# A prologue rebuilt: weights on ScalarE, the second half image normalised early, first queries on two DMA queues

## The diff under test

- The weights of q, k and v are copied out of PSUM, scaled and rounded by ScalarE, and their low parts are made by GpSimd. Both were VectorE's. ScalarE zeroes qd_l.
- The other weights are transposed, scaled and split inside the first step, on TensorE, ScalarE and GpSimd; their biases are added near its end. The last five small loads are issued after the spread of v.
- The second half is transposed, normalised and transposed back in the prologue, in the banks p_c, and its q and k come earlier in the first step. The first image has its own input tile x_first.
- The queries of half 0 are spread by two queues: SyncE issues two of the four high parts and three of the four low parts, GpSimd the others.
- For the first image xn_l waits for xn_h only, and ScalarE writes xn after it. VectorE makes both low key blocks of half 0.
- The residual of half 0 moves to the end of GpSimd's first step, that of half 1 into its second step.

```diff
 # SyncE
+            def spread_first_q(h):
+                sp.wait_ge(q_high, h.n())
+                for j in range(2):
...
             def prologue(loop):
+                load_x(loop.half(2))
                 sp.wait_ge(q_zero_set[0], 2)
-                spread_q(loop.half(0))
+                spread_first_q(loop.half(0))
                 sp.wait_ge(v_const_set, 5)
                 spread_v(loop.half(0))
+                load_late()
 # GpSimd
+            def spread_first_q(h):
+                pool.wait_ge(q_zero_set[0], 2)
+                pool.wait_ge(q_high, h.n())
+                for j in range(2, QUADS):
+                    head_pair = slice(32 * j, 32 * j + 32)
+                    pool.dma_start(qd_h[head_pair, h.par, j, :].bitcast(F32), q_h[head_pair, :].bitcast(F32)
+                                   ).then_inc(first_q_high_dma[j - 2], 16)
...
             def prologue(loop):
                 rstd1_of(loop.half(0))
+                qkv_weights_low()
+                pool.wait_ge(w_ready, 1)
+                set_sum_columns(0)
+                set_sum_columns(1)
+                pool.wait_ge(v_const_set, 5)
+                rstd1_of(loop.half(1))
+                spread_first_q(loop.half(0))
                 pool.memset(qd_h[:, 1].bitcast(F32), 0.0).then_inc(q_zero_set[1], 1)
                 pool.memset(qd_l[:, 1].bitcast(F32), 0.0).then_inc(q_zero_set[1], 1)
-                k_low_block(loop.half(0))
-                rstd1_of(loop.half(1))
-                pool.wait_ge(ob_kept, 1)
-                residual(loop.half(0))
 # TensorE
             def prologue(loop):
                 a = loop.half(0)
                 pe.wait_ge(ident_set, 2)
                 a_transpose(a)
-                load_qkv_weights()
+                load_qkv_weights(loop.half(1))
                 a_back(a)
                 pe.wait_ge(w_ready, 1)
                 a_q(a)
                 a_k(a)
+                a_back(loop.half(1))
                 a_v(a)
-                load_weights()
-                a_transpose(loop.half(1))
-                load_biases()
                 pe.wait_ge(const_ready, 4)
...
                 b_score(b, 0)
+                if not with_c:
+                    a_q(a)
...
                 b_scoreT(b, 0)
                 if not with_c:
-                    a_back(a)
+                    a_k(a)
...
                 b_scoreT(b, 2)
+                if not with_c:
+                    load_weights()
                 if with_next:
                     a_transpose(next_a)
...
+                if not with_c:
+                    load_biases()
                 b_attn(b, 3)
 # ScalarE
+            def load_weights():
+                act.wait_ge(wT_ready, 2)
+                act.activation(wT[:, 3:7, :], p_c[0][:], ACT.Copy)
+                act.activation(wT[:, 7:10, :], p_c[1][:, 0:3 * C], ACT.Copy).then_inc(wT_kept, 1)
+                act.wait_ge(wT_kept, 2)
+                act.activation(w_full[:, O_, :], wT[:, 3, :], ACT.Copy)
+                act.activation(w_full[:, F1_:F1_ + 2, :], wT[:, 4:6, :], ACT.Copy, scale=col(G2))
+                act.activation(w_full[:, F2_:F2_ + 2, :], wT[:, 6:8, :], ACT.Copy).then_inc(w_scaled, 1)
+                act.wait_ge(w_scaled, 2)
+                act.activation(wh[:, 2:7], w_full[:, 2:7], ACT.Copy).then_inc(w_high, 1)
...
                 act.activation(table_sink[:, 2:3], ident[:, 0:1], ACT.Exp)
-                a_xn(a)
+                act.activation(qd_l[:, 0], ident[:, 0:1].unsqueeze(2).to_broadcast([128, QUADS, HALF]), ACT.Copy, scale=0.0
+                               ).then_inc(q_zero_set[0], 1)
+                load_qkv_weights()
+                first_xn(a)
...
                 a_v(a)
+                first_xn(loop.half(1))
...
                 b_exp(b, 2)
+                if not with_c:
+                    load_weights()
 # VectorE
             def prologue(loop):
-                a = loop.half(0)
+                a, other = loop.half(0), loop.half(1)
+                head_columns()
                 a_stats(a)
                 a_aggregate(a)
-                load_qkv_weights()
                 a_norm(a)
+                a_stats(other)
+                a_aggregate(other)
                 load_qkv_biases()
-                head_columns()
                 a_xn(a)
+                a_norm(other)
                 a_q(a)
                 a_k(a)
-                a_k_low_block(a)
-                load_weights()
-                a_stats(loop.half(1))
-                a_aggregate(loop.half(1))
-                load_biases()
+                a_k_low_block(a, 0)
+                a_k_low_block(a, 1)
+                a_xn(other)
```

More of the change, by code:

```diff
@@ L107, in follows, with first_image, second @@
         return not isinstance(self.loop.i, int) or 2 * self.loop.i + self.c - back >= 0
+    def first_image(self):
+        return not self.follows(2)
+    def second(self):
+        return self.follows(1) and not self.follows(2)
 class Part(Half):
@@ L261, in build @@
         pool_waits, pe_waits, dve_waits = sem("pool_waits"), sem("pe_waits"), sem("dve_waits")
-        QKV_W_LOADS, W_LOADS = 4, 17
+        Q_HIGH_ELSEWHERE, Q_LOW_ELSEWHERE = 2, 1
+        QKV_W_LOADS, W_LOADS, W_LATE_LOADS = 4, 12, 5
         def col(k, n=1, rows=128):
@@ L278, in c_banks, with x_of, x_landed, norm_banks @@
             return p_a if h.early else p_c
+        def x_of(h):
+            return (x_first if h.first_image() else x_in)[:, h.par, :]
+        def x_landed(h):
+            return (x_first_dma[h.par], 16) if h.first_image() else (x_dma[h.par], h.of_parity(2, times=16))
+        def norm_banks(h):
+            return p_c if h.second() else p_a
         def images(eng, prologue, step_even, step_odd, epilogue):
@@ L339, in _, with load_late @@
             with nc.allow_non_contiguous_dma(reason="biases and gains, one element per partition"):
-                for k, v, n in ((OUTB, out_b, 1), (G2, ln2_g, 1), (B2, ln2_b, 1), (FC1B, fc1_b, 2), (FC2B, fc2_b, 1),
-                                (BO, bo, 1)):
+                for k, v, n in ((OUTB, out_b, 1), (G2, ln2_g, 1), (B2, ln2_b, 1), (FC1B, fc1_b, 2)):
                     load(col(k, n), column(v, n))
-                load(col(BQ, rows=E), column(bq))
-            load(kv_bias[:, 0:E], bass.AP(bk.tensor, 0, [[0, 128], [1, E]]))
-            load(kv_bias[:, E:2 * E], bass.AP(bv.tensor, 0, [[0, 128], [1, E]]))
+            def load_late():
+                with nc.allow_non_contiguous_dma(reason="biases, one element per partition"):
+                    load(col(FC2B), column(fc2_b), w_late_dma)
+                    load(col(BO), column(bo), w_late_dma)
+                    load(col(BQ, rows=E), column(bq), w_late_dma)
+                load(kv_bias[:, 0:E], bass.AP(bk.tensor, 0, [[0, 128], [1, E]]), w_late_dma)
+                load(kv_bias[:, E:2 * E], bass.AP(bv.tensor, 0, [[0, 128], [1, E]]), w_late_dma)
+            def spread_first_q(h):
+                sp.wait_ge(q_high, h.n())
+                for j in range(2):
+                    head_pair = slice(32 * j, 32 * j + 32)
+                    sp.dma_start(qd_h[head_pair, h.par, j, :].bitcast(F32), q_h[head_pair, :].bitcast(F32)
+                                 ).then_inc(q_high_dma, 16)
+                sp.wait_ge(q_low, h.n())
+                for j in range(3):
+                    head_pair = slice(32 * j, 32 * j + 32)
+                    sp.dma_start(qd_l[head_pair, h.par, j, :].bitcast(F32), q_l[head_pair, :].bitcast(F32)
+                                 ).then_inc(q_low_dma, 16)
             def spread_q(h):
@@ L380, in prologue @@
             def prologue(loop):
+                load_x(loop.half(2))
                 sp.wait_ge(q_zero_set[0], 2)
-                spread_q(loop.half(0))
+                spread_first_q(loop.half(0))
                 sp.wait_ge(v_const_set, 5)
                 spread_v(loop.half(0))
+                load_late()
                 sp.wait_ge(q_zero_set[1], 2)
             def step_even(loop, more, c):
-                if more:
+                if more and c:
                     load_x(loop.half(2))
@@ L420, in _, with set_sum_columns @@
             pool.wait_ge(v_const_set, 1)
-            for a in range(2):
-                for s in range(2):
+            def set_sum_columns(s):
+                for a in range(2):
                     pool.memset(vd[64 * a:64 * a + 64, s, :, a, DH, :], 1.0).then_inc(v_const_set, 1)
-            pool.wait_ge(v_const_set, 5)
             def waited():
@@ L436, in residual @@
                 for v in range(2):
-                    last = pool.tensor_scalar(in_windows(x_res[:, h.par, :], v), in_rows(x_in[:, h.par, :], v),
+                    last = pool.tensor_scalar(in_windows(x_res[:, h.par, :], v), in_rows(x_of(h), v),
                                               out_b2[:, 0:1], None, ALU.add)
@@ L494, in step @@
                     rstd2_of(c)
+                if with_c and not with_tail:
+                    residual(b)
```

(85 more changed lines are left out.)

78 lines of the change are left out of this document (31 added, 47 removed).

## What the kernel has to compute

```python
# block 1: windows of 8x8 tokens, 8 heads of 16
normed = _layernorm(win, ln1_g, ln1_b)
q, k, v = heads(jnp.split(normed @ in_w.T + in_b, 3, axis=-1))
attn = jax.nn.softmax(einsum('bhsd,bhtd->bhst', q, k) / sqrt(dh), axis=-1)
win = win + einsum('bhst,bhtd->bhsd', attn, v) @ out_w.T + out_b
y = win                                     # back to rows
y = y + silu(_layernorm(y, ln2_g, ln2_b) @ fc1_w.T + fc1_b) @ fc2_w.T + fc2_b
# block 2, N = 1024 pixels, E = 64
q, k, v = wq @ y + bq, wk @ y + bk, wv @ y + bv
out = wo @ ((q k^T / N) v) + bo + y
```

## Baseline

| | before |
|---|---|
| time, median of 3 runs | 371.89 us (371.31 to 372.36) |
| profiled execution: time, span | 372.43 us, 370.6 us |
| TensorE busy | 345.2 us (93%) |
| VectorE, ScalarE, GpSimd busy | 290.8 us (78%), 239.6 us (65%), 167.6 us (45%) |
| busy before the first scores (0 to 20.80 us): TensorE, VectorE, ScalarE, GpSimd | 11.36, 12.63, 6.09, 10.04 us |
| first scores of half 0, 1, 2, 3 start at | 20.80, 37.45, 55.45, 75.00 us |
| TensorE busy in a 22 us stretch of the middle (84 to 106 us) | 21.94 us |
| qd_h<-q_h, one transfer, from issue to landing | 2.0 us, SyncE's queue |

### One profiled run, no edit

The page is one execution under the profiler, slowest core; times in us unless marked ns, Lnnn a source line. Parts: engine busy times, 40 slices in busy tenths (PEclk is TensorE's granted clock), DMA queues, the critical chain, the costliest instruction groups (busy, mean ns, idle before and its releaser), DMA issues.

```text
span 370.6 us, 9790 instructions
## 1 busy us (share of the span) xinstructions
PE 345.2 (93%) x3349; PEld 294.3 (79%) x3349; DVE 290.8 (78%) x862; ACT 239.6 (65%) x438; POOL 167.6 (45%) x176
## 2 busy tenths in 40 slices
PE   3679999999999999999999999999999999999754
PEld 2567788888888888888888888888888888888543
DVE  7388879898788888798788878798788878686552
ACT  1425667684968667684968667685958577665530
POOL 6363063636446534636446434635446434441520
PEclk9999999999999999999999999999999999999985
DMA  4133131312223031312123031312222130300001
GB/s 131 29 93 74 43 85 33 77 40 58 63 78 85 19 95 57 78 35 69 65 66 83 21 92 57 82 32 72 70 64 78 27 86 31 81 9 28 30 1 57
DMA packets 31714, 21.98 MB, mean 59 GB/s; under 512 B 22416, under 2 KB 23504, under 8 KB 31696
## 3 DMA queue, kind: packets, MB, share of 16 engines
q1 hardware_dynamic: 31696, 21.75, 21.4%
HBM read 4.95 MB, written 4.19 MB: 25 GB/s over the span
## 4 chain that ended last, share of the span: by engine, by line
PE 74%; issue 4%; DVE 4%; ACT 2%; POOL 1%; DVEq 0%; POOLq 0%; ACTq 0%
PE p_scoreT L634 12%; PE p_c L530 11%; PE p_score L612 9%; PE p_attn L653 8%; PE p_a L530 6%; PE p_a L594 4%; PE p_scoreT L638 4%; PE p_c L711 4%; PE p_d L530 3%; DVE xn_tok L1108 3%; PE p_c L682 2%; PE p_a L578 2%; PE p_c L669 2%; PE p_a L568 2%; PE p_c L688 2%
## 5 line engine op out<-in xcount | busy, mean ns | idle before, releaser
L466 POOL TENSOR_TENSOR hid_l<-hid,hid_h 128x512 fp32r<-128x512 f32 x30 | 40.4, 1368 | 42.1 <-ACT hid_h L948 40.4
L612 PE MATMUL p_score<-kd_h,qd_h 128*128 128x128 f32 (+1 forms) x512 | 55.8, 251 | 0.8 <-DVE row_max L1161 0.8
L1161 DVE TENSOR_REDUCE row_max<-p_score 128x8 f32<-128x512 f32 x64 | 44.0, 687 | 13.6 <-PE p_score L612 13.6
L612 PEld LDWEIGHTS p_score<-kd_h,qd_h 128*128 128x128 f32 (+1 forms) x512 | 49.9, 163 | 5.8 <-DVE row_max L1161 2.4
L914 ACT ACTIVATE probs<-p_scoreT 128x512 f32<-128x512 f32 x64 | 38.6, 604 | 23.4 <-PE p_scoreT L638 23.2
L471 POOL TENSOR_TENSOR y_l<-y,y_h 128x512 fp32r<-128x512 f32 (+1 forms) x17 | 20.7, 1217 | 68.0 <-ACT y_h L928 68.0
L653 PEld LDWEIGHTS p_attn<-vd,probs 128*64 128x64 f32 x1024 | 36.2, 140 | 17.9 <-issue 9.6
L653 PE MATMUL p_attn<-vd,probs 128*64 128x34 f32 x1024 | 45.4, 244 | 2.7 <-ACT probs L914 2.7
L458 POOL TENSOR_SCALAR kd_l<-k_l,head_a 128x512 fp32r<-128x512 f32 x16 | 26.7, 1672 | 39.5 <-DVE k_l L1143 24.1
L634 PE MATMUL p_scoreT<-qd_h,kd_h 128*128 128x256 f32 x128 | 39.3, 307 | 0.0
L450 POOL TENSOR_TENSOR rstd<-rstd,minus_half 128x4 f32<-128x4 f32 (+1 forms) x33 | 35.5, 1076 | 2.7
(11 more groups left out here) (182 smaller groups left out, 880.9 us busy)
## 6 DMA issues: line engine op xcount, KB each, us to landing
x_in<-in_x SPq DMA_DIRECT2D x16, 256.0 KB, 2.7
qd_h<-q_h SPq DMA_DIRECT2D x64, 64.0 KB, 2.0
qd_l<-q_l SPq DMA_DIRECT2D x64, 64.0 KB, 2.0
vd<-v_tok SPq DMA_DIRECT2D x64, 64.0 KB, 2.2
out<-out_sb SPq DMA_DIRECT2D x16, 256.0 KB, 2.0
fc_rows<-in_L_conv_fc_w SPq DMA_DIRECT2D x2, 128.0 KB, 2.7
in_w_rows<-in_L_conv_in_w SPq DMA_DIRECT2D x1, 192.0 KB, 2.6
out_w_rows<-in_L_conv_out_w SPq DMA_DIRECT2D x1, 64.0 KB, 2.5
```

The costliest lines, as they stand in the source:

```text
L466: pool.tensor_tensor(hid_l[:, t], hid[:, t], hid_h[:, t].bitcast(F32), ALU.subtract).then_inc(hid_low[t], 1)
L612: last = pe.matmul(p_score[0:rows, 2 * KEYS * j:2 * KEYS * (j + 1)], qd_h[:, h.par, j, 2 * KEYS * p:2 * KEYS * p + rows], kd_h[:, h.par, 2 ...
L1161: dve.tensor_reduce(row_max[:, p % 2], p_score[:].rearrange("row (h k) -> row h k", h=HEADS), AXIS_X, ALU.max).then_inc(max_ready[p], 1)
```

## A guess before measuring

The prediction took TensorE, 93% busy, to bound the running kernel, and the change to act only on the first 37 us. Sum: 371.9 - 2.6 (first scores) - 0.5 (first step) = 368.8 us, range 366.9 to 370.8.

## On the chip

Run time went up by 0.8%.

The changed kernel takes 375.09 us (median of 13 runs, 374.0 to 377.83), beside 372.36 us for the kernel before in the same sessions: ratio 1.008, 95% interval 1.0056 to 1.0104. It is slower by about 3 us. Forecast were 368.8 us and "faster".

What follows compares the result with a forecast made beforehand.

Steps and rivals of the forecast that it cites:

- The first step: First step, 16.65 us before: about 1.5 us saved in TensorE's waits, about 1.0 us paid for weights, net 0.5 us gained.
- The first scores: Start of the first score matmul, 20.80 us before: about 18.2 us forecast, a gain of 2.6 us.
- GpSimd's queue: Query delivery before the first scores: an allowance, backed by no row, moving their start from 17.5 to about 18.2 us.
- ScalarE's weight copies: First step: some 3 us ahead of the last exponential (1.33 us spare); with TensorE's 1.3 us weight products, cost about 1.0 us.
- the later halves: Half images after the first 37 us: bound by TensorE, left alone by the change.
- The 22 us: Time the prediction gave for a later half image, with TensorE 93% busy.
- The strongest way to a slower kernel: Prologue and first step: GpSimd's queries 3 us late, last exponential held 2 us more; about 373.5 us; slower given 0.06.

## Afterwards

### Why the prediction was wrong

The change was forecast to make the kernel 3.1 us faster (368.8 us); it made it about 3 us slower (375.09 against 372.36, ratio 1.008, 1.0056 to 1.0104).

**The main cause.** GpSimd's zeroing of the second query slots, 3.6 us of it, was moved from 7.9 us, where VectorE was mostly reading PSUM, to 16.84 us, where VectorE now makes both low key blocks of half 0 from SBUF. One of the blocks took 4.2 us instead of 0.48. VectorE's list stood still behind it, so xn_l of half 1, which TensorE's next products need, was done only at 21.75 us and the row maximum of the first scores started at 21.68. TensorE idled for 2.5 us, and its granted clock was then 0.50 until about 27 us. The first step took 20.48 us instead of 16.62. With the two zeroings on ScalarE, ahead of time, and nothing else altered, the block took 0.48 us, xn_l was done at 19.17 us, the clock stayed at 1.00 through the first step, which took 15.68 us, and the time fell from 375.09 to 372.16 us, the old kernel's time (ratio 0.9999, 0.9974 to 1.0025).

The Trainium skill, "SBUF — State Buffer", section "SBUF: two separate sides", says that VectorE in its two-port modes and GpSimd take a shared pair of ports by an exclusive lock, and that the other one blocks. The trace agrees for the zeroings: the block that met them took 4.2 us, and it ended 0.67 us after the second one did. It differs for GpSimd's key block in the loop: VectorE's cast beside it lost 0.39 us, far less than that block's 1.57 us, and there the measurement decides. That the two meet at these ports no run here shows; what the runs show is that the zeroings are the cause.

**The second cause.** The loop was held to be untouched. It became 1.96 us longer over six iterations. Two things lie behind that; the first is shown by runs, the second is read from the traces. Splitting the first spread over two queues made the waits for q high, q low and v of a half ask for three numbers where one had served, which put four register instructions an iteration more in TensorE's list and two in ScalarE's. With these numbers alone put into the kernel before, its loop became 1.16 us longer, with VectorE's casts as they were, and the time rose by 1.4 us (ratio 1.0037, 1.0021 to 1.0053); with the old numbers put back in the changed kernel, its loop lost 0.69 us. And VectorE's cast of the row maximum, which meets GpSimd's key block in every even step, took 0.81 us instead of 0.42; with the old numbers back it still did, and the loop was still 1.27 us longer than before (1.24 with the zeroings moved as well). Together 1.16 and 1.27 us would be 2.43, and 1.96 was measured, so the two delays do not simply add. That the cast is what holds the rest of the loop up was not tried by a run. Nor was what makes GpSimd start its block 0.15 us ahead of the cast instead of 0.07; both stay open.

**Point by point.**

- The first scores were to come forward by 2.6 us, to about 18.2: right. They started at 18.45, 2.4 us earlier. The queries were written 0.86 us earlier, with 1.1 forecast; from there to the scores took 3.97 us, with 4.0 forecast. Of these 4.0, some 0.7 us were put on for GpSimd's queue without a row to go by, and that guess came out by luck. The queries on that queue were the last to land (TensorE waited 1.09 us for them), 3.3 us after their first issue.
- The first step was to save about 1.5 us, by the queries and keys of the second half in TensorE's waits, and to pay 1.0 us for the weights: this is the term that failed, +3.9 us where -0.5 stood. The mechanism that it named held: without the zeroings in the way the first step took 15.68 us, 0.9 us less than before, with 0.5 forecast. What the sum left out was where GpSimd's own work had moved. It counted GpSimd's list only for the delivery of the queries; what that list does to VectorE beside it was put at nothing, without a reason. The trace of before had the hint: in the first two steps the cast of the row maximum took 0.43 us alone and 0.80 to 0.81 beside GpSimd's key block (at 32.57 and 50.90 us).
- ScalarE's weight copies, ahead of the last exponential, and TensorE's weight products were to cost about 1 us in the first step: right as a wait. TensorE stood 1.14 us for the last exponential. With the zeroings and numbers put right and the scaling moved behind that exponential the wait was gone, and the first step took 14.57 us instead of 15.94; the gain over the whole kernel (370.24 us against 370.97) was within the spread of the runs.
- The change was said to leave the later halves alone: wrong, by 2 us in the loop, as above. The 22 us that it gave for a later half image is also a misreading (an iteration of two halves takes 41.54 us), but the sum does not use it.
- The strongest way to a slower kernel was to be a late GpSimd queue, with ScalarE's weights: it was not. That queue's queries came last, but in time for scores 2.4 us earlier than before, and ScalarE's copies cost what the sum had for them.

With the zeroings moved to ScalarE and the old numbers restored the rebuilt prologue is faster than the old one: 370.97 us, ratio 0.9965 (0.9942 to 0.9989). So 1.3 of the 3.1 us forecast are there once these two side effects are undone; the loop, still 1.24 us longer than before, takes most of the rest.

### What to carry to other kernels

When work moves in time on one engine, look at what every other engine does in the stretch where it lands, not only at who waits for it: GpSimd's zeroings held VectorE up here for 3.7 us, which no row of their old place showed. A wait value inside a loop is an instruction when it comes from the loop's index (10 on TensorE here instead of 6); keep counts such that the waits of one iteration share one number, and a special first iteration should make up its missing counts before the loop. An idle stretch of TensorE can cost about as much again as itself in granted clock: here 2.5 us idle, and then 2.45 us more for the same products.

### What the runs showed of the hardware

- A VectorE block of 128x512 from SBUF to SBUF took 0.48 us alone and 4.2 us when GpSimd zeroed two tiles of 128x2048 beside it (1.83 us each, back to back): it ended 0.67 us after the second, although it had been waiting when that one began.
- Beside a GpSimd tensor_scalar of 1.57 us a cast of VectorE lost only 0.39 us (0.42 to 0.81), or lost nothing while GpSimd lost 0.27 us (1.57 to 1.84). The cast paid where GpSimd had started 0.15 us ahead of it, GpSimd where it had started 0.07 us ahead.
- One register instruction more ahead of TensorE's products widened the gap there from 0.33 to 0.49 us; four an iteration in TensorE's list, with two in ScalarE's, cost 0.12 us an iteration of the changed kernel and 0.19 us of the kernel before.
- After an idle stretch of 2.5 us the granted clock was 0.50 for some 5 us, and the same list of matmuls took 6.39 instead of 3.94 us. After a wait of 1.13 to 1.14 us for the last exponential the clock fell to 0.50 in three traced executions (zeroings moved, numbers restored, both) and not in a fourth (the changed kernel).
